# Fourteen sign tiles of two heads made in the first stage and kept in DRAM, with the row of s1 they need stored four times

### What is the reference?

```python
h = jnp.einsum('ni,hif->hnf', x, W)
s1 = jnp.einsum('hnf,hf->hn', h, a1)
s2 = jnp.einsum('hnf,hf->hn', h, a2)
scores = jax.nn.leaky_relu(s1[:, :, None] + s2[:, None, :], negative_slope=0.2)
scores = jnp.where(adj[None] > 0, scores, -9e15)
att = jax.nn.softmax(scores, axis=-1)
out = jnp.einsum('hnm,hmf->hnf', att, h)
out = jnp.transpose(out, (1, 0, 2)).reshape(N, 512)
return layernorm(x + elu(out))
```

### Which lines change?

In heads 1 and 5, the first 7 of the 12 steps are "kept" steps, 14 in all. The fourth sign tile of each is made by ACT in the first stage, one after each of the tiles m = 19, 19, 20, 21, 21, 22, 23, 24, 24, 26, 28, 30, 32 and 34, into places of `pos` and `neg` that are not yet in use, stored in DRAM and loaded back into `sign` when the step before last has been masked. Of the other three tiles of a kept step, ACT makes all three in five of the seven steps and two in the other two (g = 3 and 6), in which DVE makes one. For the early signs the transposed s1 is taken three tiles sooner, stored four times, and the rows of heads 1 and 5 are loaded in four pieces of 32 partitions, each piece from its own copy. The loads of the weighed units in the second stage are put in the order of the steps.

```diff
--- before.py
+++ after.py
@@ -59,12 +59,23 @@
     BOTH, EACH_BYTE = POS | NEG, 0x01010101
     FLOOR, TINY, HUGE = 2.0 ** -18, 1.0e-30, 1.0e30
 
+    KEPT_HEADS, KEPT_GROUPS = (1, 5), 7
+    KEPT = len(KEPT_HEADS) * KEPT_GROUPS
+
+    def is_kept(s):
+
+        return s // GROUPS in KEPT_HEADS and s % GROUPS < KEPT_GROUPS
+
     def dve_tiles(s):
 
+        if is_kept(s):
+            return 1 if s % GROUPS % 3 == 0 and s % GROUPS else 0
         return 0 if s < RING + SIGNS else 1
 
-    s1_rows = nc.dram_tensor("s1_rows", [H, R], f32, kind="Internal").ap()
+    COPIES = 4
+    s1_rows = nc.dram_tensor("s1_rows", [COPIES, H, R], f32, kind="Internal").ap()
     weighed_rows = nc.dram_tensor("weighed_rows", [SPILL_TO - SPILL_FROM, P, H * F1], f32, kind="Internal").ap()
+    kept_signs = nc.dram_tensor("kept_signs", [KEPT_GROUPS, len(KEPT_HEADS), P, R], i8, kind="Internal").ap()
     f_s_rows = nc.dram_tensor("f_s_rows", [2 * H, N], f32, kind="Internal").ap()
     f_h_rows = nc.dram_tensor("f_h_rows", [MT, P, D], f32, kind="Internal").ap()
 
@@ -198,6 +209,9 @@
             s2_max_ready, c_ready, shifted, exps_done, ratio_ready = sem("s2_max_ready"), sem("c_ready"), sem("shifted"), sem("exps_done"), sem("ratio_ready")
             joined, weighed, vp_high, vp_ready = sem("joined"), sem("weighed"), sem("vp_high"), sem("vp_ready")
             sign_act, sign_dve = sem("sign_act"), sem("sign_dve")
+            kept_row_loaded, kept_made = sem("kept_row_loaded"), sem("kept_made")
+            kept_stored = [sem(f"kept_stored{i}") for i in range(2 * G)]
+            sign_loaded = [sem(f"sign_loaded{i}") for i in range(SIGNS)]
             pos_ready, masks_ready, masks_used = sem("pos_ready"), sem("masks_ready"), sem("masks_used")
             scaled, acc_read, total_ready = sem("scaled"), sem("acc_read"), sem("total_ready")
             den_ready, rden_ready = sem("den_ready"), sem("rden_ready")
@@ -217,9 +231,10 @@
             EARLY, LATE = slice(0, H - 3), slice(H - 3, H - 1)
             ACT_Y = (ROW_HALVES[0][1:], ROW_HALVES[1][2:])
             S1_GROUPS = -(-J // G)
-            S1_AT = S1_GROUPS * G + 6
-
-            EARLY_AT, EARLY_EVERY = S1_AT + 12, 4
+            S1_AT = S1_GROUPS * G + 3
+
+            EARLY_AT, EARLY_EVERY = S1_AT + 15, 4
+            KEPT_AT = 19
             SPILL_LAG = 10
             GATHER_AT = 3
             assert EARLY_AT + RING * EARLY_EVERY + 1 < MT
@@ -227,6 +242,25 @@
             def bytes_made(m):
 
                 return 0 if m < XS else (min(m, 28) - XS + 1) * 27 // 20 + max(m - 28, 0) * 3 // 4
+
+            kept_row = (neg[:, 2], pos[:, 2])
+            kept_tiles = (pos[:, 3].bitcast(i8), neg[:, 3].bitcast(i8))
+
+            def kept_tile(k):
+
+                return KEPT_AT + k * 5 // 7 if k < 9 else EARLY_AT + 2 * (k - 9)
+
+            def kept_place(k):
+
+                return k % (2 * G)
+
+            def kept_before(k):
+
+                return sum(1 for n in range(k) if kept_place(n) == kept_place(k))
+
+            def kept_loads(s):
+
+                return sum(1 for n in range(s % SIGNS, s + 1, SIGNS) if is_kept(n))
 
             def early(m):
 
@@ -281,7 +315,7 @@
 
                         sp.wait_ge(sign_act, GROUPS * (h - 1))
                         sp.wait_ge(sign_dve, GROUPS * (h - 1))
-                    sp.dma_start(s1_b[:, h % 2, :], s1_rows[h:h + 1, :].broadcast_to([P, R])).then_inc(row_loaded[h % 2], 16)
+                    sp.dma_start(s1_b[:, h % 2, :], s1_rows[0, h:h + 1, :].broadcast_to([P, R])).then_inc(row_loaded[h % 2], 16)
 
                 def spill(m):
 
@@ -318,11 +352,23 @@
                     for m in range(TPC * c - SPILL_LAG, TPC * c - SPILL_LAG + TPC):
                         if SPILL_FROM <= m < SPILL_TO:
                             spill(m)
+                    for k in range(KEPT):
+                        if c == (kept_tile(k) + 7) // TPC:
+                            g, i = divmod(k, len(KEPT_HEADS))
+                            sp.wait_ge(kept_made, k + 1)
+                            sp.dma_start(kept_signs[g, i], kept_tiles[kept_place(k) // G][:, kept_place(k) % G, :]).then_inc(kept_stored[kept_place(k)], 16)
+                    if c == S1_AT // TPC + 3:
+                        sp.wait_ge(s1_copied, 1)
+                        sp.dma_start(s1_rows.rearrange("c h (j p) -> (h j) c p", p=P),
+                                     s1_t[:][:, None, :].broadcast_to([H * J, COPIES, P])).then_inc(s1_stored, 16)
                     if c == S1_AT // TPC + 4:
-                        sp.wait_ge(s1_copied, 1)
-                        sp.dma_start(s1_rows.rearrange("h (j p) -> (h j) p", p=P), s1_t[:]).then_inc(s1_stored, 16)
+                        sp.wait_ge(s1_stored, 16)
+                        for h, row in zip(KEPT_HEADS, kept_row):
+                            for i in range(COPIES):
+                                at = slice(i * P // COPIES, (i + 1) * P // COPIES)
+                                sp.dma_start(row[at].rearrange("p t n -> p (t n)").bitcast(f32),
+                                             s1_rows[i, h:h + 1, :].broadcast_to([P // COPIES, R])).then_inc(kept_row_loaded, 16)
                     if c == S1_AT // TPC + 6:
-                        sp.wait_ge(s1_stored, 16)
                         load_row(0)
                 late = TPC * CHUNKS - SPILL_LAG
                 for m in range(bytes_made(TPC * (CHUNKS - 1)), MT):
@@ -335,15 +381,20 @@
                 for u in range(SPILL_FROM // UT, SPILL_TO // UT):
                     load_unit(u)
                 load_row(1)
-                for u in range(SPILL_TO // UT, UNITS):
-                    if u >= 2 * UPH - 1 and (u + 1) % UPH == 0 and u + 1 < UNITS:
-                        load_row((u + 1) // UPH)
-                    if u == 3 * UPH + 3:
+                for s in range(1, STEPS):
+                    if s % GROUPS == 2 and GROUPS < s < (H - 1) * GROUPS:
+                        load_row(s // GROUPS + 1)
+                    if is_kept(s):
+                        h, g = divmod(s, GROUPS)
+                        sp.wait_ge(pos_ready, s - SIGNS + 1)
+                        sp.dma_start(sign[:, s % SIGNS, G - 1, :], kept_signs[g, KEPT_HEADS.index(h)]).then_inc(sign_loaded[s % SIGNS], 16)
+                    u = (s + 11) // UPS
+                    if s % UPS and SPILL_TO // UT <= u < UNITS and is_spilled(u):
+                        load_unit(u)
+                    if s == 3 * GROUPS + 6:
                         sp.wait_ge(masks_used, 2 * GROUPS)
                         for j in range(J):
                             sp.dma_start(z[:, j], x_own[j * P:(j + 1) * P, :].rearrange("p (h f) -> p h f", f=F)).then_inc(own_loaded, 16)
-                    if is_spilled(u):
-                        load_unit(u)
                 hints["sp"] = sp.mark_branch_hint_location()
                 for half, at in enumerate(AT):
                     sp.wait_ge(y_ready, (1, 3)[half])
@@ -434,15 +485,26 @@
 
                 def signs(s):
                     start_signs(s)
-                    for t in range(dve_tiles(s), G):
+                    for t in range(dve_tiles(s), G - is_kept(s)):
                         sign_tile(s, t)
 
                 def sign_tile(s, t):
                     h, g = divmod(s, GROUPS)
                     last = nc.scalar.activation(sign[:, s % SIGNS, t, :], s1_b[:, h % 2, :], ACT.Sign,
                                                 bias=s2p[:, 0, g * G + t, h:h + 1])
-                    if t == G - 1:
+                    if t == G - 1 - is_kept(s):
                         last.then_inc(sign_act, 1)
+
+                def keep_sign(k):
+
+                    g, i = divmod(k, len(KEPT_HEADS))
+                    if k == 0:
+                        act.wait_ge(kept_row_loaded, 16 * COPIES * len(KEPT_HEADS))
+                    act.wait_ge(s2_ready, g + 1)
+                    if kept_before(k):
+                        act.wait_ge(kept_stored[kept_place(k)], 16 * kept_before(k))
+                    nc.scalar.activation(kept_tiles[kept_place(k) // G][:, kept_place(k) % G, :], kept_row[i].rearrange("p t n -> p (t n)").bitcast(f32), ACT.Sign,
+                                         bias=s2p[:, 0, g * G + G - 1, KEPT_HEADS[i]:KEPT_HEADS[i] + 1]).then_inc(kept_made, 1)
 
                 def high_pos(u):
                     act.wait_ge(weighed, u + 1)
@@ -503,6 +565,9 @@
                     if m == S1_AT + 1:
                         act.wait_ge(s1_turned, 1)
                         nc.scalar.copy(s1_t[:], psum[0:H * J, S1_BANK, 0:P]).then_inc(s1_copied, 1)
+                    for k in range(KEPT):
+                        if kept_tile(k) == m:
+                            keep_sign(k)
                     s, t = early(m)
                     if 0 <= s < RING + SIGNS and t == 0:
                         start_signs(s)
@@ -599,6 +664,13 @@
                         dve.wait_ge(near_ready, (s + 1) * G)
```

(7 more changed lines are left out.)

### What does the profiler show before the change?

One profiled execution on the slowest core, in us unless ns is written; L12 is line 12 of the kernel. 1 busy time (PEld: TensorE's weight loads), 2 busy tenths in 40 slices (PEclk: granted clock), 3 DMA queues, 4 the chain that ended last, 5 costly groups with the idle time before them and its releaser, 6 DMA issues. The chain is left out here.

```text
span 447.4 us, 13435 instructions; the slowest of 8 cores (442.7 to 447.4 us)
## 1 busy us (share of the span) xinstructions
PE 404.0 (90%) x5570; PEld 329.4 (74%) x5570; DVE 416.3 (93%) x718; ACT 349.0 (78%) x522; POOL 26.1 (6%) x33
## 2 busy tenths in 40 slices
PE   3679989999999988999999999999999999999920
PEld 1234444444444488999999999999999999999920
DVE  3669999989998899999999999999999999999993
ACT  4125454577787549999999999999999999999721
POOL 0000000000000000001011011011001002003000
PEclk9799999999999999999999999999999999999975
DMA  6667999988996353302262202302202202100012
GB/s 175 224 190 230 283 290 309 298 294 277 304 341 208 109 132 73 63 6 46 62 142 52 60 3 49 63 1 51 61 4 49 62 1 51 27 3 2 3 71 74
DMA packets 47969, 53.04 MB, mean 119 GB/s; under 512 B 33008, under 2 KB 33056, under 8 KB 47904
## 3 DMA queue, kind: packets, MB, share of 16 engines
q1 hardware_dynamic: 47904, 52.13, 40.4%
HBM read 44.14 MB, written 7.99 MB: 117 GB/s over the span
## 5 line engine op out<-in xcount | busy, mean ns | idle before, releaser
L442 ACT ACTIVATE sign<-s_b,s2p 128x768 int8<-128x768 f32 x294 | 250.0, 921 | 5.4 <-DVE pos L605 5.3
L962 PE MATMUL psum<-ring,pos 128*128 128x130 f16 x2304 | 162.9, 219 | 7.9 <-DVE neg L618 4.8
L962 PE MATMUL psum<-vn,neg 128*128 128x130 f16 x2304 | 161.8, 220 | 0.0
L928 PE MATMUL psum<-w_hl,ring 128*128 128x512 f16 x576 | 135.3, 387 | 13.5 <-DVE ring L535 11.9
L962 PEld LDWEIGHTS psum<-ring,pos 128*128 128x128 fp8e4 x2304 | 138.9, 97 | 10.5 <-issue 9.6
L962 PEld LDWEIGHTS psum<-vn,neg 128*128 128x128 fp8e4 x2304 | 138.2, 98 | 0.0
L928 PEld LDWEIGHTS psum<-w_hl,ring 128*128 128x128 f16 x576 | 53.9, 99 | 75.1 <-ACT ring L404 12.4
L605 DVE SCALAR_TENSOR_TENSOR pos<-sign,near 128x768 uint32<-128x768 uint32 x96 | 91.0, 948 | 0.7 <-ACT sign L442 0.7
L424 ACT ACTIVATE vn<-big 128x520 f16<-128x520 f32 x48 | 31.0, 647 | 37.7 <-DVE big L568 37.6
L586 DVE TENSOR_SCALAR sign<-s_b,s2p 128x768 uint8<-128x768 f32 x90 | 55.4, 615 | 0.0
L618 DVE TENSOR_SCALAR neg<-pos 128x1536 uint32<-128x1536 uint32 x46 | 43.7, 949 | 0.1
(11 more groups left out here) (76 smaller groups left out, 161.1 us busy)
## 6 DMA issues: line engine op xcount, KB each, us to landing
vn<-in_x_c SPq DMA_DIRECT2D x24, 512.0 KB, 6.4
work<-in_adj_t SPq DMA_DIRECT2D x20, 384.0 KB, 6.5
adj_more<-in_adj_t SPq DMA_DIRECT2D x18, 384.0 KB, 7.3
weighed_rows<-big SPq DMA_DIRECT2D x24, 260.0 KB, 6.3
big<-weighed_rows SPq DMA_DIRECT2D x24, 260.0 KB, 4.0
s_b<-in_adj_t SPq DMA_DIRECT2D x10, 384.0 KB, 6.7
s_b<-s_rows SPq DMA_DIRECT2D x8, 384.0 KB, 4.3
vn<-in_x_own SPq DMA_DIRECT2D x6, 256.0 KB, 5.7
```

Of the source, the lines that this page charges most:

```text
L442: last = nc.scalar.activation(sign[:, s % SIGNS, t, :], s1_b[:, h % 2, :], ACT.Sign, bias=s2p[:, 0, g * G + t, h:h + 1])
L928: last = nc.tensor.matmul(psum[:, h_bank(m), :], x_hl[:, m % XS, xh, k, :], w_hl[:, wh, k, :], start=k == 0 and n == 0, stop=k == KT - 1 a ...
L962: last = nc.tensor.matmul(acc_of(h, j, side), mask[:, s % RING, t, j * P:(j + 1) * P].bitcast(f8), values, start=first and j == rows[0], s ...
```

### How long did it take before?

| | before |
|---|---|
| time, median of 3 runs | 448.07 us (447.74 to 449.49) |
| time of the profiled execution | 449.19 us |
| its span on the slowest core | 447.4 us (cores 442.7 to 447.4 us) |
| PE busy | 404.0 us (90%) |
| DVE busy | 416.3 us (93%) |
| ACT busy | 349.0 us (78%) |
| DMA moved | 53.04 MB, mean 119 GB/s |

### What was expected?

The prediction took PE as the second stage's floor, just behind DVE, and PE as full in the first stage with little transfer room. It summed 448.1 - 4.0 + 1.0 = 445.1 us, 8 times in 10 between 442.8 and 449.0.

### Faster or slower?

Slower: a run takes 0.67% more time than it did.

The kernel with the change takes 450.85 us (median of 10 runs) against 448.0 us before (10 runs beside them): 1.0067 times as long, 95% interval 1.005 to 1.0085. The forecast was 445.1 us, between 442.8 and 449.0.

What follows compares the result with a forecast made beforehand.

Steps and rivals of the forecast that it cites:

- PE is the floor of the second stage: Second stage: DVE sets the pace, PE 0.67 us in 40 behind; of PE's 4.8 us waiting, 4.0 us come off.
- DVE's lead: Second stage: each kept head lets DVE lay up some 2.4 us of masks ahead, enough for the following heads' gathers.
- ACT's 12.9 us of sign tiles: First stage: 14 tiles of 0.92 us fit closely into ACT's idle 13.3 us (60 to 90) and 8.9 us (90 to 130).
- The added transfers: First stage: kept tiles and two rows, 2.2 MB, about 7 us at 305 GB/s, could delay adjacency tiles; 1 us counted.
- The bound of 7 us: First stage: time of all 2.2 MB of added transfers at 305 GB/s, used in full only for the 451 us case.
- the 1 us: First stage: loss counted for late adjacency tiles stopping DVE, added to the forecast sum.
- The way to the other side: First stage: 7 us of transfers delay adjacency and PE, 4 us return, 451 us; slower by over 0.5% given 0.12.

### Why was the prediction wrong?

**The main cause.** The kernel became slower because the two rows of s1 for the early signs, 786 KB in eight loads, are issued at 58 to 61 us on the slowest core, in a stretch in which the transfers were already full (DMA busy for 0.96 of 60 to 90 us before, at 305 GB/s) and in which DVE and PE have no slack. The tiles of the adjacency then arrive late (DVE waits for them for 5.8 us instead of 2.2 on the slowest core), DVE splits x late, and PE stands. With the part of the rows alone, no tile kept, the kernel took 453.22 us, 1.12% longer than before, and the first stage from PE's wait at about 55 us to the first mask took 102.7 us against 98.1 (with the whole change 102.8). Without the eight loads this stretch took 99.0 us and the kernel 449.23 us. The same loads at 100 us, where there is room (DMA busy for 0.84 of 90 to 110 us before), left it at 98.4 us and 448.75 us. So the loads at that place are shown to be enough for the loss; how it divides between their bytes and the time for which they hold the queue is not.

**Step by step.**

- *PE is the floor of the second stage, and what can be won is its 4.8 us of waiting for masks, of which 4.0 come back.* Right in kind, a little too large: that stage went from 271.8 to 268.8 us on the mean core, 3.0 us. PE's waits for the negative masks fell from 4.3 to 1.9 us on the mean core (4.8 to 1.3 on the slowest); two to five waits stay on each core, so DVE's lead does not cover all of them.
- *ACT's 12.9 us of sign tiles fit into its idle time of the first stage.* Nearly: beside the loss of the rows the stretch takes 102.8 us with the tiles and 102.7 without them. An estimate from the mean span (from a core's first to its last instruction, the mean of all eight cores over all runs) leaves about 1 us to the tiles, their stores and their waits (446.4 us with the change and 3.0 us given back, against 448.3 with the rows alone). The wait for a place (4.2 us on ACT, 2.7 us on PE behind it) looked like a second cause in the trace; with sixteen places for the kept tiles instead of eight it was gone, and the stretch took 103.1 us. With the rows also loaded in one piece each, one step of the queue later, it took 102.2 us, and the mean span fell from 446.4 to 445.1 us.
- *The added transfers are 2.2 MB, about 7 us at 305 GB/s; 1 us is counted for them.* This is the step that failed. The first stage lost 4.8 us on the mean core and up to 7.1. The bound of 7 us had been worked out, and so had the full DMA; the 1 us stood on no row. The way to the other side (all 7 us delay the adjacency, 4 us come back, 451 us) had the late adjacency right, but it is luck that the 450.85 us measured lie next to its time: the rows, a third of the added bytes, were enough for the loss, which on the mean core was 4.8 us and not 7, and 3.0 us came back and not 4.

**The sum as measured.** -3.0 + 4.8 = +1.8 us on the mean core, next to the 2.1 us by which the mean span grew (444.3 to 446.4 us). The slowest core decides, and two cores lost 7 us of the first stage, so that the time moved by 2.85 us.

**What of the loads it is.** With 688 KB less in the same eight issues behind the same wait, the stretch is 2.6 us shorter (102.7 to 100.2 us); at the 299 GB/s that DMA moved from 55 to 90 us before, 688 KB are 2.3 us. But the queue also stood 1.2 us less on the mean core (4.9 against 6.1 us), and the mean span fell by only 1.6 us (448.3 to 446.7), with 2.0 us more to come off when the eight small loads go too (444.7). So at this place the bytes and the issuing both count, and the parts are not separated. At 100 us all the bytes with a hold of 4.4 to 5.9 us cost next to nothing (444.8 against 444.7 us), and the rows in one piece each, with a hold of 1.1 to 1.4 us, left the stretch at 102.9 us with the tiles kept, though ACT then waited 2.4 to 5.7 us for the rows. Reading one row for many partitions is not the cause: distinct rows took 102.5 us. It is not shown either how the 1.4 MB of stored tiles would count if the rows cost nothing, as no run keeps tiles without loading the rows.

**The rate and the pieces.** The page "HBM Reference" of the Trainium skill (Specifications (TRN2)) gives about 358 GB/s for each core when both cores of a pair stream. Over stretches of 20 to 40 us the trace stays below it: 279 to 312 GB/s where DMA was busy for 0.96 to 1.00 of the time, and that measured rate is the one the sum needs. Over 10 us it comes near: from 80 to 90 us with the change the eight cores moved 327 to 367 GB/s. The page "DMA: Bandwidth & Descriptors" of the Trainium skill (Rules for kernel authors) advises against two transfers to disjoint partition halves, since both share the same engines. The runs agree as far as they go: four pieces for each row gave 102.8 us, one piece 102.9, though the place differed by one chunk too.

### What carries over to other kernels?

Where the profile shows DMA busy for 0.95 or more of a stretch, and the engine that eats its tiles is full too, count the added bytes at the measured rate as time on the path, and as no upper bound: here 786 KB at 300 GB/s are 2.6 us, and the eight loads cost 3.6 us of the span of the mean core (448.3 against 444.7 us). Look for a stretch with room: the same loads 40 us later cost 0.1 us (444.8 against 444.7). A wait that a trace shows behind a first one need not be worth its length: taking ACT's wait of up to 4.2 us away changed nothing by itself (446.3 against 446.4 us), and 1.3 us together with SP's wait for the stored s1 ahead of the rows. A gain that moves work from a stage bound by engines into one bound by transfers has to be summed over both. And one profiled execution can mislead on the size of a part: the spans of all cores over all runs are the check.

### What did the runs show that was not expected?

- Few bytes can cost much: eight loads with only an eighth of the bytes (98 KB), issued at the same place behind the same wait, still took 2.0 us more of the mean span than no loads (446.7 against 444.7 us), while all 786 KB at 100 us took 0.1 us.
- A wait of PE can cost more than its length: with the rows alone, PE stood for 3.75 us on the slowest core, the granted clock was then 0.50 (1.2 GHz, the lower of its two levels) from 74 to 80 us, and 12 matmuls that take 2.75 us at 1.00 took 5.28 us. Behind a wait of 2.44 us on another core of that run they took 2.75 us.
- The loss is uneven: before, all eight cores went through the stretch in 98.1 us; with the change they took 100.5 to 105.1 us. Why one core loses 7 us and another 2.4 us was not found.
- Turning s1 three tiles sooner, storing it four times and loading head 0's row two chunks sooner, with nothing else, took 0.5 us of the mean span (444.7 against 444.2 us) and 0.23% of the time (1.001 to 1.0036).
